# The last four tiles of a shared expert's down products, walked by column quarters

## What was changed

Tiles 0 to 11 stay as they were. For tiles 12 to 15 the loops over tiles and quarters are exchanged: quarter 0 of the four tiles first, then quarter 1, and so on, with the PSUM bank now picked by the tile. A 512-column piece is evicted and stored by itself (256 KB), in `y_sh[n % 2]`, whose four quarters hold the pieces of four tiles. The weight loads into the down halves are gated on the new order: piece 4 on the fourth product of the last stage, piece 5 on the eighth, and so on.

```diff
+    FULL = NG - 4
...
-        for T in range(NG):
+        for T in range(FULL):
...
+        for p in range(16):
+            y.wait_ge(v_she if p % 2 == 0 else a_she, FULL * 2 + p // 2 + 1)
+            T = FULL + p % 4
+            n = p // 4
+            y.dma_start(out=ysh_dram[T * 128:(T + 1) * 128, n * 512:(n + 1) * 512],
+                        in_=y_sh[n % 2][:, p % 4 * 512:(p % 4 + 1) * 512]
+                        ).then_inc(d_ypc[n % 2], 16)
...
             else:
-                g.wait_ge(p_shd, (NG - 1) * 4 + c - 3)
+                g.wait_ge(p_shd, FULL * 4 + (c - 3) * 4)
             g.indirect_dma_start(
                 out=slot[e][:, c * 4096:(c + 1) * 4096], out_offset=None,
...
-            for tt in range(4):
+            for tt in range(4 if st < NST - 1 else 0):
...
-                if T == NG - 4:
-                    xpose(1)
+        for p in range(16):
+            n, tt = p // 4, p % 4
+            t.wait_ge(v_she if p % 2 == 0 else a_she, FULL * 2 - 2 + p // 2 + 1 if p < 4
+                      else FULL * 2 + (p - 4) // 2 + 1)
+            for e in range(2):
+                for dc in range(DCN):
+                    o = (e * 8 + dc) * 512 + tt * 128
+                    w = 16384 + n * 4096 + dc * 512
+                    mm = t.matmul(pb[4 + p % 4][:, 0:512], hT_sh[:, o:o + 128],
+                                  slot[e][:, w:w + 512],
+                                  start=(e == 0 and dc == 0), stop=(e == 1 and dc == DCN - 1))
+            mm.then_inc(p_shd, 1)
+            if p == 3:
+                xpose(1)
...
+        for p in range(1, 16, 2):
+            n = p // 4
+            if n < 2:
+                s.wait_ge(d_ysh[n], 16 * FULL // 2)
+            else:
+                s.wait_ge(d_ypc[n % 2], 16 * 4)
+            s.wait_ge(p_shd, FULL * 4 + p + 1)
+            s.activation(out=y_sh[n % 2][:, p % 4 * 512:(p % 4 + 1) * 512],
+                         in_=pb[4 + p % 4][:, 0:512], func=AF.Copy, bias=0.0,
+                         scale=1.0).then_inc(a_she, 1)
```

More of the change, by code:

```diff
@@ L229, in build_program @@
     d_ysh = [sem(f"d_ysh{i}") for i in range(2)]
+    d_ypc = [sem(f"d_ypc{i}") for i in range(2)]
+    FULL = NG - 4
     d_xg = [sem(f"d_xg{i}") for i in range(3)]
@@ L391, in sp_program @@
         y.wait_ge(p_shd, NG * 4)
-        y.wait_ge(d_ysh[0], 16 * NG // 2)
-        y.wait_ge(d_ysh[1], 16 * NG // 2)
+        y.wait_ge(d_ysh[0], 16 * FULL // 2)
+        y.wait_ge(d_ysh[1], 16 * FULL // 2)
+        y.wait_ge(d_ypc[0], 16 * 8)
+        y.wait_ge(d_ypc[1], 16 * 8)
         for h in range(3):
@@ L970, in at_copy @@
                          func=AF.Copy, bias=0.0, scale=1.0).then_inc(a_at, 1)
-        s.wait_ge(d_ysh[0], 16 * NG // 2)
-        s.wait_ge(d_ysh[1], 16 * NG // 2)
+        for p in range(1, 16, 2):
[8 more added lines that the diff above has]
+                         scale=1.0).then_inc(a_she, 1)
+        s.wait_ge(d_ysh[0], 16 * FULL // 2)
+        s.wait_ge(d_ysh[1], 16 * FULL // 2)
+        s.wait_ge(d_ypc[0], 16 * 8)
+        s.wait_ge(d_ypc[1], 16 * 8)
         def gelu(b):
@@ L1209, in dve_program @@
                               pb[4 + n][:, 0:512]).then_inc(v_she, 1)
-            if T == NG - 4:
+        v.wait_ge(d_tokix, 16)
+        v.tensor_copy(pair_f[:], pair_i[:]).then_inc(v_pair, 1)
+        v.wait_ge(v_pair, 1)
+        v.tensor_scalar(half_f[:], pair_f[:], float(TC), float(-TC), ALU.is_ge,
+                        ALU.mult).then_inc(v_pair, 1)
+        v.wait_ge(v_pair, 2)
+        v.tensor_add(pair_f[:], pair_f[:], half_f[:]).then_inc(v_pair, 1)
+        v.wait_ge(v_pair, 3)
+        v.tensor_copy(tokix[:], pair_f[:]).then_inc(v_tok, 1)
+        xT_out(0)
+        for p in range(0, 16, 2):
+            n = p // 4
+            if n < 2:
+                v.wait_ge(d_ysh[n], 16 * FULL // 2)
+            else:
+                v.wait_ge(d_ypc[n % 2], 16 * 4)
+            v.wait_ge(p_shd, FULL * 4 + p + 1)
+            v.tensor_copy(y_sh[n % 2][:, p % 4 * 512:(p % 4 + 1) * 512],
+                          pb[4 + p % 4][:, 0:512]).then_inc(v_she, 1)
+            if p == 2:
                 xT_out(1)
-        v.wait_ge(d_ysh[0], 16 * NG // 2)
-        v.wait_ge(d_ysh[1], 16 * NG // 2)
+        v.wait_ge(d_ysh[0], 16 * FULL // 2)
+        v.wait_ge(d_ysh[1], 16 * FULL // 2)
+        v.wait_ge(d_ypc[0], 16 * 8)
+        v.wait_ge(d_ypc[1], 16 * 8)
         v.wait_ge(p_shd, NG * 4)
```

## The computation

```python
x = L0_attn_hidden_states                 # (2, 8192, 2048)
xn = _layernorm(x, axis=-1)
s = _L0_attn_ref(xn, ...)                 # per-token linear attention, with Wo at the end
g = _silu(_L0_ffn_ref(xn, ...))
x = x + s * g

# _L0_ffn_ref: 2 shared experts for every token, 16 routed ones with the top 2 taken
sh_mid = gelu(einsum('th,ehd->ted', xt, Wsh_up))            # H = 2048, D = 1024
shared_out = einsum('ted,edh->th', sh_mid, Wsh_down)
probs = softmax(xt @ W_router)
top_v, top_i = top_k(probs, 2)
gate = sum(one_hot(top_i, 16) * top_v[..., None], axis=1)
rt_mid = gelu(einsum('th,ehd->ted', xt, Wrt_up))
routed_out = einsum('ted,edh->th', rt_mid * gate[:, :, None], Wrt_down)
return shared_out + routed_out
```

## Baseline

| | before |
|---|---|
| time, median of 3 | 2885.39 us (2878.49 to 2965.82) |
| profiled execution | 2873.07 us, span 2872.0 us on the slowest core |
| spans of the 8 cores | 2802.7 to 2872.0 us |
| TensorE busy | 2166.8 us (75%) |
| chain that ended last | PE 41%, DMA 33%, DVE 8% |
| first L777 row (block 0's up products) | starts at 1584.45 us |
| TensorE's longest wait between 1515 and 1760 us | 44.5 us, L777 on DMA `slot<-wex,widx_i` |

### Profiler output for the unedited kernel

One profiled execution on the slowest core, in us unless ns is written; L12 is line 12 of the kernel. 1 busy time (PEld: TensorE's weight loads), 2 busy tenths in 40 slices (PEclk: granted clock), 3 DMA queues, 4 the chain that ended last, 5 costly groups with the idle time before them and its releaser, 6 DMA issues.

```text
span 2872.0 us, 32933 instructions; the slowest of 8 cores (2802.7 to 2872.0 us)
## 1 busy us (share of the span) xinstructions
PE 2166.8 (75%) x10882; PEld 1014.3 (35%) x10882; DVE 899.0 (31%) x1469; ACT 727.6 (25%) x1004; POOL 815.1 (28%) x865
## 2 busy tenths in 40 slices
PE   1335979699796432999999397787787887879887
PEld 1222434244342010444444143343343433434333
DVE  3555026456367730000001021111111111115667
ACT  3442126356364620110111011111111110122332
POOL 0000145153343620000011265454554544520000
PEclk9999989699797555999999699899998999989998
DMA  9976967476571029411027779999999999988997
GB/s 245 293 247 166 147 126 130 104 128 107 127 127 49 3 50 200 90 73 65 39 85 149 182 147 189 202 187 195 193 190 197 188 190 193 190 173 289 330 335 300
DMA packets 140498, 475.43 MB, mean 166 GB/s; under 512 B 58544, under 2 KB 67504, under 8 KB 100784
## 3 DMA queue, kind: packets, MB, share of 16 engines
q0 software_dynamic: 92176, 278.42, 53.0%
q1 hardware_dynamic: 48160, 194.90, 20.2%
HBM read 1144.69 MB, written 118.10 MB: 440 GB/s over the span
## 4 chain that ended last, share of the span: by engine, by line
PE 41%; DMA 33%; DVE 8%; another core or an unknown queue 7%; issue 6%; ACT 3%; DVEq 1%; POOL 1%; SPq 1%; ACTq 0%; POOLq 0%
DMA y_scr<-y_b,pair_i 17%; PE pb L625 14%; PE pb L736 8%; PE pb L755 8%; DMA ys_b<-ysh_scr 5%; PE pb L804 5%; DMA x_tm<-xs 3%; DMA slot<-wex,widx_i 2%; DMA x_tm<-x 2%; DMA xn_st<-xT_scr 2%; PE pb L777 2%; PE pb L690 2%; DVE st_bn L1015 1%; DVE kr_b L1169 1%
## 5 line engine op out<-in xcount | busy, mean ns | idle before, releaser
L525 POOL DMA_INDIRECT slot<-wex,widx_i x384 | 382.9, 997 | 589.5 <-PE pb L804 349.5
L625 PE MATMUL pb<-xn_st,wbuf 128*128 128x512 bf16 x2048 | 469.8, 385 | 46.6 <-DMA xn_st<-xT_scr 43.8
L804 PE MATMUL pb<-slot,hT 128*128 128x512 bf16 x1536 | 377.6, 404 | 166.3 <-DVE y_b L1229 161.3
L777 PE MATMUL pb<-slot,xgT 128*128 128x512 bf16 x1536 | 353.5, 383 | 65.9 <-DMA slot<-wex,widx_i 57.9
L625 PEld LDWEIGHTS pb<-xn_st,wbuf 128*128 128x128 bf16 x2048 | 201.4, 99 | 300.3 <-issue 70.1
L804 PEld LDWEIGHTS pb<-slot,hT 128*128 128x128 bf16 x1536 | 153.0, 103 | 370.1 <-issue 227.3
L736 PE MATMUL pb<-xT_sh,slot 128*128 128x512 bf16 x1024 | 224.5, 382 | 78.3 <-DMA xT_sh<-xT_scr 78.3
L836 PE MATMUL pb<-slot,at_c 128*128 128x512 bf16 x1024 | 235.5, 393 | 33.7 <-ACT at_c L968 29.5
L777 PEld LDWEIGHTS pb<-slot,xgT 128*128 128x128 bf16 x1536 | 148.7, 99 | 241.6 <-issue 76.5
L755 PE MATMUL pb<-slot,hT_sh 128*128 128x512 bf16 x1024 | 221.8, 379 | 3.0 <-ACT hT_sh L952 3.0
L602 PE MATMUL pb<-id_sb,xn_tm 128*128 128x128 bf16 x512 | 59.7, 309 | 174.7 <-ACT xn_tm L865 174.7
(11 more groups left out here) (138 smaller groups left out, 2339.1 us busy)
## 6 DMA issues: line engine op xcount, KB each, us to landing
wbuf<-wq POOLq DMA_DIRECT2D x64, 512.0 KB, 6.0
y_b<-y_scr SPq DMA_DIRECT2D x32, 1024.0 KB, 29.3
x_tm<-xs SPq DMA_DIRECT2D x16, 1024.0 KB, 9.9
xT_scr<-xT_st SPq DMA_DIRECT2D x32, 512.0 KB, 4.8
x_tm<-x SPq DMA_DIRECT2D x16, 1024.0 KB, 7.9
wbuf<-wk POOLq DMA_DIRECT2D x32, 512.0 KB, 6.1
wbuf<-wv POOLq DMA_DIRECT2D x32, 512.0 KB, 5.8
slot<-wex POOLq DMA_DIRECT2D x16, 1024.0 KB
```

The costliest lines, as they stand in the source:

```text
L525: g.indirect_dma_start(out=slot[e][:, c * 4096:(c + 1) * 4096], out_offset=None, in_=wex_d, element_offset=c * 128 * 4096, in_offset=bass. ...
L625: mm = t.matmul(pb[j % 2][:, 0:ST], wbuf[j % 3][:, kc * 128:(kc + 1) * 128], bass.AP(xn_st, kc * 128, [[KCN * ST, 128], [HID, 4], [1, 128] ...
L777: mm = t.matmul(pb[2 + b % 2 * 4 + hf][:, 0:512], xgT[b % 2][:, kc * 128:(kc + 1) * 128], slot[e][:, o:o + 512], start=(kc == 0), stop=(kc ...
L804: mm = t.matmul(pb[4 + n % 2][:, 0:512], hT[b % 2][:, dc * 128:(dc + 1) * 128], slot[e][:, w:w + 512], start=(dc == 0), stop=(dc == DCN - 1))
```

## Expected

The prediction took the queue of weight loads to bound the kernel at the shared-to-routed hand-over. Filling 19 us of idle DMA time, entered as 2885 - 20, gave 2865 us, range 2847 to 2885 us.

## Timing with the edit

Change in run time: -0.92%.

The changed kernel took 2865.31 us (median of 14 runs, 2848.68 to 3040.64) against 2885.53 us for the kernel before (median of 14, 2872.12 to 3052.61). The ratio is 0.9908, 95% interval 0.9879 to 0.9937. Some executions of every kernel had one die at a lower clock: the ratios leave them out, the profile of after shown here is of an undisturbed execution on the second chip (2864.69 us, span 2863.6 us), and of the first trace of the changed kernel only the four cores of the undisturbed die are used.

The account below looks back on a forecast made before the run.

Parts of the forecast that it names:

- What bounds the hand-over: From shared to routed experts, the weight-load queue binds: TensorE waits 44.5 us for block 1's up pieces behind eight down pieces.
- The size: Before the first down piece, 19 us of idle DMA time fill with loads, so the queue empties that much earlier.
- The ceiling: Last pair of loads, a quarter of 62 us, still comes at about 1584 us: gain at most 36 us.
- The danger named: Small stores queue among weight loads, delaying the third and fourth quarters 15 us each: about 2910 us; slower by over 2%: 0.03.
- the routed blocks shift as a whole: Routed blocks behind the hand-over are again held by transfers, as the 31.63 us at 1705.83 us, and keep the gain.

## Review

### Why the prediction was right

Two terms are used below. The *hand-over* is the time from the first transpose of the first routed block, block 0, at the start of the last four shared tiles, to the first routed down product. The *stretch* is its part up to block 1's first up product.

**The main cause.** The gain comes from the earlier issue of the weight loads for the first routed blocks; the rest of the change only makes it possible. With the new order, the small evictions and the small stores all kept, and the loads alone gated as late as before, the kernel took 1.0002 times the time of the kernel before (0.9973 to 1.003), where the whole change took 0.9936 on the same chip and 0.9908 on the first.

**What bounds the hand-over: right.** The prediction put the limit at the queue of weight loads, because TensorE stood still for 44.5 us until block 1's up pieces were through behind eight down pieces. That wait went down to 9.1 us in the mean of the cores with the change, and was 46.2 us with the loads alone gated late again.

**The size: right in the number, partly by luck.** The prediction summed the DMA engines' idle time between the up pieces and the first down piece, 19 us, and said the queue would empty that much earlier. The hand-over fell from 120.3 us to 97.4 us (to 101.6 us on four cores of an earlier trace), by 22.9 and 18.7 us; against the run with the loads gated late, on the same chip, 24.6 us. In the total, 0.9908 is 27 us (18 to 35) and 0.9936 is 18 us (11 to 26) of 2885; the forecast gain of 20 lies in both. That the median came out at the forecast to the microsecond is luck.

The idle time did go. But the sum took what lies ahead of block 1's first up product as given, and that changed. Means of the 8 cores over the stretch, in us of the 16 DMA engines' time (the queue's share of it, times the length):

| | length | GpSimd's queue | SyncE's queue | idle | MB moved |
|---|---|---|---|---|---|
| kernel before | 109.9 | 70.2 | 20.7 | 19.0 | 21.0 |
| loads gated late | 111.5 | 72.4 | 23.0 | 16.2 | 21.0 |
| first pair of down pieces alone early | 101.4 | 73.6 | 23.1 | 4.8 | 20.7 |
| the change | 86.7 | 75.1 | 12.0 | 0 | 17.0 |
| the change, third `y_sh` buffer | 90.8 | 78.5 | 12.2 | 0 | 17.0 |

From the kernel before to the change, the idle time gives 19 us. SyncE's queue gives 8.7 us more, because its 3.7 MB of loads for the end of the kernel, which wait for the last stores, now go out behind block 1's up pieces; GpSimd's transfers take back 4.9 us for about the same bytes. Against the run with the loads gated late, on the same chip, the three terms are 16.2, 11.0 and 2.7 us. The last two terms are not in the prediction and partly cancel. With only the first pair of down pieces released early, SyncE's loads stay ahead, and against late gates the stretch fell by 10.1 us for 11.4 us of idle time filled: that shows the filling by itself. How much of the whole change's gain came from SyncE's loads going later was not measured by a run of its own.

**The ceiling: only its size was off, and nothing hung on it.** The prediction said that the last pair of loads comes no earlier than before and put it at a quarter of a 62 us burst, 15.5 us, which bounds the gain at 36 us. With only the first pair released early, the burst of six pieces took 50.3 us against 62.3 us for eight in the kernel before (63.9 us with late gates on the same chip), so a pair is 12 to 14 us; the burst also held SyncE's loads. The ceiling was not reached: the DMA engines had work throughout.

**The danger named: it came, and cost nothing that a run shows.** The prediction feared that the small stores would queue among the weight loads and hold up the evictions. They did: a 256 KB piece took 22 to 25 us from issue to landing (median of a core) on five cores, against 6.5 to 9.6 us on the eight cores with the loads gated late, and block 0 waited 11.1 us for the last evictions. But what block 1 waits for did not come sooner without that. With a third `y_sh` buffer, so that fewer evictions wait for stores, block 0's wait fell to 1.1 us, the wait for block 1's weights rose from 9.1 to 25.4 us, the hand-over was 101.7 us instead of 97.4, and the time was 0.9917 of the kernel before (0.9876 to 0.9958), the same as the change within the intervals. The chain of waits of the changed kernel runs through a store of 37.89 us; taking the wait for the store away showed that the weight loads end no earlier without it. The late stores also did something that the prediction did not have: they held SyncE's 3.7 MB of loads back until block 1's weights were through.

**Nothing is given back later that can be told: right.** The prediction let the routed blocks shift as a whole. From the first to the last routed down product the mean of the cores is 936.6 us before and, on the second chip, 940.6 with the change, 941.3 with one pair early, 945.2 with the third buffer and 941.4 with the loads gated late and no gain; the differences, from one trace each, do not follow the gain.

The Trainium skill (DMA: Bandwidth & Descriptors, section "Issuing engines are not separate DMA queues") says that DMAs issued from different engines run on the same 16 DMA engines and interleave. The trace agrees: SyncE's stores became about three times as slow, from 6.5 to 9.6 us to 22 to 25 us, when only GpSimd's loads were moved beside them.

What stays open is why the third buffer's hand-over was 4.3 us longer than the change's (101.7 against 97.4). The table puts 3.4 us of it in GpSimd's transfers, which took 78.5 us instead of 75.1. The stores of the last quarter go out earlier there and so share the engines with the weight loads, which would fit, but no run tested it.

### What to carry to other kernels

When a phase ends with a burst of loads that all wait for its last products, look at the DMA engines just before the burst. The idle time there is a first estimate of what an order that frees the buffers one by one can win, and here a better one than the length of the wait: 16 to 19 us idle, 23 to 25 us won at the hand-over, 44.5 us waited. Then list what else lies in the burst and what releases it: here another queue's 3.7 MB changed places and took 8.7 us of DMA time out of the stretch, which the estimate had not counted.

A wait may cost nothing even where the chain of waits runs through it, if another, longer path ends at the same place; to tell which of the two binds, remove the first and see whether the second grows.

### What the runs showed of the hardware

In these runs the latency of a store followed the loads beside it more than its size. Medians of the cores: 256 KB pieces landed after 6.5 to 9.6 us with the weight loads gated late, 13.5 to 14.5 us with one pair of them early (four cores), 22 to 25 us with all early (five cores), and 35.2 to 41.7 us with all early and a third buffer, where more pieces were issued before earlier ones had landed. A full 1 MB tile had taken 8.5 us before, on the slowest core.

TensorE's 32 up products of block 0 took 7.07 us right behind the shared products and 9.76 us after a wait of 12.94 us. Granted clock of the changed kernel's slowest core in five stretches (bounds, length, PE busy, clock, DMA share, GB/s):

```profile
1590.00:1600.00 10.00, 10.00 (x48) 1.00 1.03 200
1601.00:1613.00 12.00, 0.00 (x0) 0.68 1.02 195
1613.50:1618.50 5.00, 4.96 (x12) 0.50 1.02 232
1618.50:1623.30 4.80, 4.79 (x21) 0.95 1.02 214
1630.00:1636.00 6.00, 5.92 (x20) 0.50 0.58 185
```

The first stretch is the last shared products, the second is idle, the third and fourth are block 0's up products, the fifth begins with block 1's. The clock was full (1.00, 2.4 GHz) in the shared products, at half (0.50, 1.2 GHz) when block 0 began after the idle stretch, back at 0.95 in its second half, and at half again after the wait of 6.79 us for block 1's weights. The Trainium skill (TensorE: Matmul & The Clock Gate, Part 1) says that the throttled state is the default and activity releases it; the trace agrees. The 2.7 us (9.76 - 7.07) did not show in the time: block 0 ended at 1623.3 us, and block 1's weights came at 1630 us.
